# Three-stage attention and FFN pipeline on eight cores: the correction matmul moved behind the QKV matmuls, transposes into the deferred queue, epilogue units re-paced

## What was changed

In `emit_P1` the 24 projection matmuls now come first and open the accumulation; the transpose of the statistics, its copy and the correction matmuls are a new unit, `emit_P1c`, behind them. The transposes of four units lose `direct=True`, so they take their turn in the queue wherever their unit is deferred. In the steady steps the rotary unit `emit_P1b` is now added ahead of `emit_epiA1`, and the later units have other places. In the first two steps the unit that builds the FFN weights goes ahead of `head`.

```diff
--- before.py
+++ after.py
@@ -415,7 +415,7 @@
             for c in range(8):
                 P.add("pe", (lambda c_: lambda e: e.transpose(
                     t_ps[:, c_ * 128:(c_ + 1) * 128], ctxs[:, c_ * 128:(c_ + 1) * 128], eyeb[:]))(c),
-                    reads=ctx_deps + ["eyeb"], writes=(["t_ps"] if c in (0, 7) else []), direct=True)
+                    reads=ctx_deps + ["eyeb"], writes=(["t_ps"] if c in (0, 7) else []))
             P.add("dve", lambda e: e.tensor_copy(out=ctxt[:], in_=t_ps[:]),
                   reads=["t_ps"], writes=["ctxt"])
             P.wf_flag = True
@@ -483,27 +483,29 @@
                       reads=["x1f"], dsem="dbg", writes=["dbgchain"])
 
         def emit_P1(s, i, bx, first, skip_xt=False):
-            par = (s * NT + i) % 2
-            sr1 = srow1b if par else srow1
-            P.add("pe", (lambda s_: lambda e: e.transpose(t_ps[0:2, 0:128], s_[:], eyeb[:]))(sr1),
-                  reads=[f"srow1{par}", "eyeb"], writes=["t_ps"], direct=True)
-            P.add("dve", lambda e: e.tensor_copy(out=srt1[:], in_=t_ps[0:2, 0:128]),
-                  reads=["t_ps"], writes=["srt1"])
-            for nb in range(3):
-                P.add("pe", (lambda nb_: lambda e: e.matmul(
-                    qkv_ps[:, nb_ * 512:(nb_ + 1) * 512], srt1[:],
-                    corrq[:, nb_ * 512:(nb_ + 1) * 512], start=True, stop=False))(nb),
-                    reads=["srt1"] + (corrq_deps if first else []),
-                    writes=(["qkv"] if nb == 0 else []))
             for nb in range(3):
                 for c in range(8):
                     P.add("pe", (lambda nb_, c_: lambda e: e.matmul(
                         qkv_ps[:, nb_ * 512:(nb_ + 1) * 512],
                         xt[:, c_ * 128:(c_ + 1) * 128],
                         wqkv[:, c_ * 1536 + nb_ * 512: c_ * 1536 + (nb_ + 1) * 512],
-                        start=False, stop=(c_ == 7)))(nb, c),
+                        start=(c_ == 0), stop=False))(nb, c),
                         reads=["xt"] + (wq_deps if first else []),
-                        writes=(["qkv"] if (nb, c) == (2, 7) else []))
+                        writes=(["qkv"] if (nb, c) == (0, 0) else []))
+
+        def emit_P1c(s, i, bx, first):
+            par = (s * NT + i) % 2
+            sr1 = srow1b if par else srow1
+            P.add("pe", (lambda s_: lambda e: e.transpose(t_ps[0:2, 0:128], s_[:], eyeb[:]))(sr1),
+                  reads=[f"srow1{par}", "eyeb"], writes=["t_ps"])
+            P.add("dve", lambda e: e.tensor_copy(out=srt1[:], in_=t_ps[0:2, 0:128]),
+                  reads=["t_ps"], writes=["srt1"])
+            for nb in range(3):
+                P.add("pe", (lambda nb_: lambda e: e.matmul(
+                    qkv_ps[:, nb_ * 512:(nb_ + 1) * 512], srt1[:],
+                    corrq[:, nb_ * 512:(nb_ + 1) * 512], start=False, stop=True))(nb),
+                    reads=["srt1"] + (corrq_deps if first else []),
+                    writes=(["qkv"] if nb == 2 else []))
 
         def emit_P1b(s, i, bx, first):
             par = (s * NT + i) % 2
@@ -641,7 +643,7 @@
             for c in range(8):
                 P.add("pe", (lambda c_: lambda e: e.transpose(
                     t_ps[:, c_ * 128:(c_ + 1) * 128], x1b[:, c_ * 128:(c_ + 1) * 128], eyeb[:]))(c),
-                    reads=["x1b", "eyeb"], writes=(["t_ps"] if c in (0, 7) else []), direct=True)
+                    reads=["x1b", "eyeb"], writes=(["t_ps"] if c in (0, 7) else []))
             P.add("dve", lambda e: e.tensor_copy(out=x1t[:], in_=t_ps[:]),
                   reads=["t_ps"], writes=["x1t"])
             P.wf_flag = True
@@ -658,7 +660,7 @@
 
         def emit_epiB1b(p, first):
             P.add("pe", lambda e: e.transpose(t_ps[0:2, 0:128], srow2[:], eyeb[:]),
-                  reads=["srow2", "eyeb"], writes=["t_ps"], direct=True)
+                  reads=["srow2", "eyeb"], writes=["t_ps"])
             P.add("dve", lambda e: e.tensor_copy(out=srt2[:], in_=t_ps[0:2, 0:128]),
                   reads=["t_ps"], writes=["srt2"])
             P.wf_flag = True
@@ -841,35 +843,36 @@
                 u_p2a = (lambda cs_, ci_, c_: lambda: emit_P2a(cs_, ci_, c_ % 2))(cs, ci, c)
                 u_p2b = (lambda cs_, ci_, c_: lambda: emit_P2b(cs_, ci_, c_ % 2))(cs, ci, c)
                 u_p2c = (lambda cs_, ci_, c_: lambda: emit_P2c(cs_, ci_, c_ % 2))(cs, ci, c)
+                u_p1c = (lambda cs_, ci_, c_: lambda: emit_P1c(cs_, ci_, c_ % 2, first=(c_ == 0)))(cs, ci, c)
                 if c + 1 < ntiles:
                     Ptail.append((lambda g_: lambda: emit_LN1(g_))(c + 1))
                 if c == 0:
-                    bq = [(head, False, False), (wu[1], False, False), (wu[0], False, False),
-                          (u_p1, False, False), (u_p1b, False, False),
+                    bq = [(wu[1], False, False), (head, False, False), (wu[0], False, False),
+                          (u_p1, False, False), (u_p1c, False, False), (u_p1b, False, False),
                           (u_p2a, False, False), (u_p2b, False, False), (u_p2c, False, False)]
-                    pace = list(range(8))
+                    pace = list(range(9))
                     nb_flush = 0
                 elif c == 1:
-                    bq = [(head, False, False), (wu[2], False, False), (u_p1, False, False),
-                          (u_p1b, False, False), (u_p2a, False, False),
+                    bq = [(wu[2], False, False), (head, False, False), (u_p1, False, False),
+                          (u_p1c, False, False), (u_p1b, False, False), (u_p2a, False, False),
                           (u_p2b, False, False), (u_p2c, False, False), (wu[3], False, False)]
-                    pace = list(range(7)) + [20]
+                    pace = list(range(8)) + [20]
                     nb_flush = 0
                 elif ci == 0:
-                    bq = [(head, False, False), (u_p1, True, False),
+                    bq = [(head, False, False), (u_p1, True, False), (u_p1c, True, False),
                           (epis[0], True, False), (epis[1], True, True), (epis[2], True, False),
                           (epis[3], True, False), (epis[4], True, True)]
-                    pace = [0, 1, 2, int(.50 * s_), int(.60 * s_), int(.68 * s_), int(.76 * s_)]
+                    pace = [0, 1, 2, 3, int(.50 * s_), int(.60 * s_), int(.68 * s_), int(.76 * s_)]
                     Ptail = [u_p1b, u_p2a, u_p2b, u_p2c] + Ptail
                     nb_flush = len(bq)
                 else:
-                    bq = [(head, False, False), (u_p1, True, False), (epis[0], True, False),
-                          (u_p1b, True, False), (epis[1], True, True),
+                    bq = [(head, False, False), (u_p1, True, False), (u_p1c, True, False),
+                          (u_p1b, True, False), (epis[0], True, False), (epis[1], True, True),
                           (epis[2], True, False), (epis[3], True, False), (epis[4], True, True),
                           (u_p2a, True, True), (u_p2b, True, True), (u_p2c, True, False)]
-                    pace = [0, 1, 2, 3, int(.50 * s_), int(.60 * s_), int(.68 * s_),
-                            int(.76 * s_), int(.84 * s_), int(.90 * s_), int(.95 * s_)]
-                    nb_flush = 8
+                    pace = [0, 1, 2, 3, 4, int(.46 * s_), int(.56 * s_), int(.64 * s_),
+                            int(.70 * s_), int(.76 * s_), int(.84 * s_), int(.90 * s_)]
+                    nb_flush = 9
             else:
                 bq = [(u, True, True) for u in epis]
                 pace = list(range(len(bq)))
```

## The program it belongs to

```python
# x: (16, 2048, 1024); 16 query heads, 4 KV heads, head size 64
def _L0_attn_ref(x, Wq, bq, Wk, bk, Wv, bv, Wo, bo):
    q = (x @ Wq + bq).reshape(Bx, Tx, NH, HD).transpose(0, 2, 1, 3)
    k = (x @ Wk + bk).reshape(Bx, Tx, NKV, HD).transpose(0, 2, 1, 3)
    v = (x @ Wv + bv).reshape(Bx, Tx, NKV, HD).transpose(0, 2, 1, 3)
    q = _apply_rotary(q, freqs)
    k = _apply_rotary(k, freqs)
    ...
    attn = jax.nn.softmax(scores, axis=-1)      # causal
    ctx = jnp.einsum('bhqk,bhkd->bhqd', attn, v)
    return out @ Wo + bo
...
x = x + _layernorm(attn(_layernorm(x)))
x = x + _layernorm(ffn(_layernorm(x)))          # W_real, W_imag unfolded from G1, G2
```

## The kernel as it stood

| | before |
|---|---|
| time, median of 3 runs (us) | 2707.06 (2704.66 to 2707.35) |
| the profiled execution's own time (us) | 2706.14 |
| its span (us), slowest core | 2704.6 |
| TensorE matmul busy | 1571.3 us, 58% |
| VectorE busy | 954.7 us, 35% |
| ScalarE busy | 843.1 us, 31% |
| granted TensorE clock, die 0 and die 1 | 0.662, 0.662 |

### Profiler output for the unedited kernel

The page is one execution under the profiler, slowest core; times in us unless marked ns, Lnnn a source line. Parts: engine busy times, 40 slices in busy tenths (PEclk is TensorE's granted clock), DMA queues, the critical chain, the costliest instruction groups (busy, mean ns, idle before and its releaser), DMA issues.

```text
span 2704.6 us, 27830 instructions; the slowest of 8 cores (2693.9 to 2704.6 us)
## 1 busy us (share of the span) xinstructions
PE 1571.3 (58%) x8764; PEld 621.8 (23%) x8764; DVE 954.7 (35%) x1855; ACT 843.1 (31%) x1601; POOL 30.8 (1%) x62
## 2 busy tenths in 40 slices
PE   0220455566666675667675545566666756667665
PEld 0100122222222222222222222222222222222222
DVE  0220454444343333333224444444334333332322
ACT  0000122223323344434442112222333434344443
POOL 2000000000000000000000000000000000000000
PEclk9655666667666666767576666666666656666666
DMA  7101100000000000000000000000000000000000
GB/s 124 10 4 18 39 20 24 20 20 18 18 20 20 12 12 20 16 20 12 13 16 12 20 28 20 20 20 20 20 12 20 12 20 16 20 8 9 9 8 8
DMA packets 55241, 52.86 MB, mean 20 GB/s; under 512 B 38336, under 2 KB 40512, under 8 KB 55104
## 3 DMA queue, kind: packets, MB, share of 16 engines
q1 hardware_dynamic: 47408, 37.32, 4.4%
q0 software_dynamic: 7696, 13.76, 3.3%
HBM read 46.98 MB, written 17.83 MB: 24 GB/s over the span
## 4 chain that ended last, share of the span: by engine, by line
PE 42%; DVE 25%; issue 12%; ACT 12%; DMA 8%; DVEq 1%; SPq 1%; POOL 0%; ACTq 0%; POOLq 0%
PE wf_ps L756 9%; PE qkv_ps L500 9%; PE wf_ps L650 7%; PE c_ps L720 6%; PE c_ps L731 5%; ACT e_s L725 5%; ACT e_s L736 4%; DMA d2r<-wst 3%; DMA d2i<-wst 2%; DVE ctxs L774 2%; DVE rot L523 2%; PE qkv_ps L493 2%; DVE x1f L458 2%; DMA xb<-x 1%; PE t_ps L416 1%
## 5 line engine op out<-in xcount | busy, mean ns | idle before, releaser
L725 ACT ACTIVATE e_s<-c_ps,cbias 128x512 bf16<-128x512 f32 x544 | 372.0, 684 | 397.0 <-PE c_ps L720 263.4
L736 ACT ACTIVATE e_s<-c_ps,cbias 128x512 bf16<-128x512 f32 x544 | 371.6, 683 | 202.3 <-PE c_ps L731 197.2
L720 PE MATMUL c_ps<-qt_s,kt_s 64*128 64x512 bf16 x544 | 280.6, 516 | 127.8 <-ACT e_s L725 118.9
L731 PE MATMUL c_ps<-qt_s,kt_s 64*128 64x512 bf16 x544 | 281.9, 518 | 63.8 <-ACT e_s L736 61.1
L756 PE MATMUL wf_ps<-v_s,e_s 128*128 128x65 bf16 x4352 | 243.8, 232 | 72.0 <-DVE x2f L703 52.6
L500 PE MATMUL qkv_ps<-wqkv_s,xt_s 128*128 128x512 bf16 x768 | 254.5, 466 | 0.0
L756 PEld LDWEIGHTS wf_ps<-v_s,e_s 128*128 128x128 bf16 x4352 | 221.5, 123 | 106.5 <-issue 104.6
L650 PE MATMUL wf_ps<-wffn_s,x1t 128*128 128x512 bf16 x512 | 207.1, 556 | 60.2 <-DVE x1t L645 60.2
L769 DVE RECIPROCAL recipd<-wf_ps 128x8 f32<-128x8 f32 x64 | 13.3, 207 | 533.7 <-PE wf_ps L756 381.9
L774 DVE SCALAR_TENSOR_TENSOR ctxs<-wf_ps,recipd 128x256 bf16<-128x256 f32 x128 | 156.0, 1406 | 6.9
L642 PE MATMUL t_ps<-eyeb,x1b 128*128 128x128 bf16 x256 | 32.5, 308 | 213.6 <-DVE x1b L462 213.6
(11 more groups left out here) (130 smaller groups left out, 1272.7 us busy)
## 6 DMA issues: line engine op xcount, KB each, us to landing
xf<-x SPq DMA_DIRECT2D x32, 512.0 KB, 3.3
y<-x2f SPq DMA_DIRECT2D x32, 512.0 KB, 2.6
xb<-x POOLq DMA_DIRECT2D x32, 256.0 KB, 3.5
wqkv_s<-wqkv POOLq DMA_DIRECT2D x8, 384.0 KB, 15.2
wo_s<-wo POOLq DMA_DIRECT2D x8, 256.0 KB, 26.0
d2r<-wst SPq DMA_DIRECT2D x64, 8.0 KB, 1.5
d2i<-wst SPq DMA_DIRECT2D x64, 8.0 KB, 1.5
wffn_s<-d2r SPq DMA_DIRECT2D x8, 128.0 KB, 3.1
```

The costliest lines, as they stand in the source:

```text
L720: P.add("pe", (lambda j_, H2: lambda e: e.matmul(c_ps[:, 0:512], ktv[0:64, H2, j_], qt[gpar][0:64, 4 * H2 * 128:(4 * H2 + 4) * 128], start ...
L725: P.add("act", (lambda j_: lambda e: e.activation(out=esb[:, j_ * 1024:j_ * 1024 + 512], in_=c_ps[:, 0:512], func=AF.Exp, scale=0.125, bia ...
L731: P.add("pe", (lambda j_, H2: lambda e: e.matmul(c_ps[:, 512:1024], ktv[64:128, H2, j_], qt[gpar][64:128, 4 * H2 * 128:(4 * H2 + 4) * 128] ...
L736: P.add("act", (lambda j_: lambda e: e.activation(out=esb[:, j_ * 1024 + 512:(j_ + 1) * 1024], in_=c_ps[:, 512:1024], func=AF.Exp, scale=0 ...
```

## Expected

Where the change acts, a step was taken as bound by latency between TensorE and VectorE. 2707 + 200 (29 steps) - 22 (startup) = 2885 us, 8 in 10 between 2800 and 2950; slower 0.90.

## Measured

Change in run time: +6.4%.

The changed kernel takes 2880.5 us where the kernel before, on the same chip, takes 2707.2 us (2701.7 to 2714.1). The ratio is 1.064, 95% interval 1.062 to 1.066: slower by 6.4%. The profiled execution's span is 2878.9 us on the slowest core, with a granted clock of 0.658 on both dies.

What follows compares the result with a forecast made beforehand.

Steps and rivals of the forecast that it cites:

- What bounds a step: Steady step: latency between TensorE and VectorE, each in its own order; TensorE stood still 213.6 us for the epilogue's residual.
- The gain at the head: Step's head: projection starts once xt is there, some 4 us earlier; correction and its wait cost 2 to 3 us behind it.
- The loss: Steady step: rotary ahead of the copy to ctxt, so output projection follows rotary; 7.4 + 6.2 - 6.4 us.
- The second statistics transpose and the queue: Steady step: the second statistics transpose, no longer direct, adds about 1 us more a step.
- The clock: Steady step: a clock that falls in TensorE's stall may add some; no size given.
- The start: Startup: FFN weight chain can begin some 30 us earlier than 48.19, but beside the weight loads; counted as -22 us.
- the steps' loss: 29 steady steps: about 6 us each, about 1 more for the second statistics transpose; +200 us.
- The way to the other side: Beside the rotary: TensorE finds enough queued work, late copy costs under 2 us a step, ending at 2650 us; faster 0.08.

## Review

### Why the prediction was right

The kernel became 6.4% slower, 2707.2 to 2880.5 us, where 2885 us was forecast with a range of 2800 to 2950. The main cause is one swap in a list: in the steady steps VectorE now gets the 6.4 us of rotary embedding ahead of the 0.7 us copy that feeds the output projection, so TensorE's projection of one tile no longer runs beside VectorE's rotary of another. With that order put back alone, and all else of the change kept, the kernel took 2710.6 us beside 2710.9 before the change; with that order alone in the old kernel it took 2913.8 us. The mechanism was right; one term of its sum came right by luck, and two others missed by about as much in opposite directions.

**What bounds a step.** The prediction said that a step is bound by latency between TensorE and VectorE, and that what delays the epilogue's residual delays the step. Right: in the trace the output projection's statistics come 5.2 us later in a steady step, and the whole step ends 6.2 us later. That the projection's wait was only 1.9 us in all before the change was the sign to read: a row with no wait on a copy says how much room an order has, and what would fill that room can be read off the other engine's timeline.

**The gain at the head.** It was said that the projection could start as soon as `xt` is there, some 4 us earlier, of which 2 to 3 come back behind it. Measured, the projection starts 4.4 us earlier, and the rotary 2.2 us sooner in the mean, just above the 1 to 2 us that this leaves.

**The loss.** It was said that projection and rotary would run one after the other: 7.4 us until the projection starts, plus 6.2 us, less 6.4, so 7.2. Measured, the statistics stand 5.2 + 2.2 = 7.4 us further behind the rotary's start: 7.1 us until the projection starts, plus 6.6, less 6.3. TensorE waits 188.7 us for that copy, 5.9 us a tile. That 6.2 us for the projection came so near to 6.6 is luck. It was worked out as 16 matmuls of 387 ns, but their records overlap: the same row has 129.2 us busy for 32 tiles, 4.0 us each, and in most steps the projection with its bias took 4.4 us before the change. At that length the loss would have been about 5.2 us. Behind the stop it took 6.45 us in the mean, since its first half runs at the low clock, and that made up for the overcount. With half of the rotary moved behind the copy, 3.2 us, the kernel took 2793.5 us, and a step was 3.2 us longer than before the change instead of 6.2: the 3.0 us that came back go with the VectorE time taken from ahead of the copy, not with the mere fact of a stop. On the queue's order, the Trainium skill has in "PSUM — Partial Sum Buffer", section "Engine vs sequencer instructions", that the queues of ScalarE, VectorE and GpSimd are strictly first in, first out; the trace agrees, since in the step shown the context transposes were done by 1061.8 and the copy of them began only at 1067.22, behind the start of the rotary's last operation at 1066.82.

**The second statistics transpose and the queue.** About 1 us more a step was forecast for the statistics transpose of the FFN, which no longer passes the queue. What the trace has lies at the eight transposes of the residual: score units now run between them, and the copy to `x1t` comes 1.7 us later relative to the residual. But 1.0 us is back by the end of the epilogue; that the score units already done are the reason is likely and not shown. With all transposes direct again the kernel took 2871.2 us and its steps were 5.9 instead of 6.2 us longer. The forecast for this term was too high by about 0.7 us a step, some 18 to 20 us in all.

**The clock.** The prediction left open that a clock falling in the stop may add some. It does: the granted clock in the first half of the projection behind the stop is 0.50, and from its first matmul to its last bias matmul the projection takes 6.45 us in the mean of the steady steps, 4.7 before the change (with score units between its matmuls). As VectorE now waits for its end in every tile, these 2 us or so, an estimate from those lengths, are part of the 7.4 us of loss. With the order put back the clock falls too (463 ns a matmul, 5.5 us in the mean), and there it costs little: the projection runs beside the rotary, and VectorE waits for its end in 4 tiles of 32. With half of the rotary ahead the projection still takes 6.3 us, so what is left there, 3.2 us a step, may hold as much of the clock. No run isolates its share.

**The start.** 22 us were forecast. By the slowest cores' traces 7.3 came in the changed kernel and 7.8 in the kernel with this part alone, whose median was 11.0 us below that of the kernel before; in the mean over the eight cores the traces have 10.5 and 14.4 us. The mechanism was right, the size was not: the chain begins at 15.2 instead of 48.2 us, 33 us sooner, but beside the weight loads. The term that was too large is what is left of the head start: of the 33 us the 64 writes ate 20.9 (116.7 instead of 95.9 us), of which 16.7 on the first three, which took 8.0, 8.1 and 5.1 us beside the loads instead of 1.5 each. So 11 were left at the second half's first DMA, and the second half then took a little longer too (its 64 writes began 11.1 us sooner, the readback 10.0). This term missed by some 15 us, the steps' loss (200 forecast, 181.5 measured) by some 18 in the opposite direction, and the two nearly cancel: that the sum came within 5 us is luck.

**The way to the other side.** 2650 us was given for the case that TensorE finds enough work beside the rotary. It found 0.8 us of it in the 7 us from 1061 to 1068 in the step shown.

**The sum.** Forecast +200 - 22 = +178 us; measured by the traces 28 x 6.18 + 3.9 + 4.6 - 7.3 = +174 us. The step itself was forecast at 6 to 7 us and came to 6.2.

What stays open: the moved correction, the queued transposes and the new places together cost 0.6 us a step once the order is put back, 16 us, about what that kernel gains elsewhere by its trace (9.6 us at the start, 1.9 between the sequences, 3.6 at the end). Which of them it is was not taken apart; the moved correction was never tried alone. The old places of the later units, tried in the changed kernel, gave 2892.7 us, so the new places help by a little rather than harm. The share of the low clock in the loss is open too.

### What to carry to other kernels

Where several pipeline stages share one in-order engine, look for the short operation that another engine waits on, and keep it ahead of long work that nobody waits on soon: here 0.7 us placed behind 6.4 cost 6.2 us a step, 170 us in all, at the same work, some of it through the low clock in which the late projection starts. A row with almost no wait is not a row without meaning: it may be the overlap that holds the schedule together, and it is worth asking what the new order puts in front of its releaser. A slow stretch counts only where somebody waits for its end: the slow matmuls cost little beside the rotary and stood in the chain behind it. Durations of matmuls that overlap do not add up to the time they take; the busy time does. Tell an order from its neighbours by putting back that one alone, and then by moving half of the work.

### What the runs showed of the hardware that was not expected

Small DMAs on SyncE's queue are slow beside large loads. The DMA views of the first 60 us, with KB each and median us from issue to landing, show the same four transfers of 2 KB in the changed kernel (issued from 15 to 20 us, with the weights still loading) and in the kernel before (from 52 to 57 us, the weights all there):

```profile
avec<-ta SPq DMA_DIRECT2D x4, 2.0 KB, 5.9
```

```profile
avec<-ta SPq DMA_DIRECT2D x4, 2.0 KB, 1.7
```

5.9 instead of 1.7 us. The 8 KB writes behind them took 8.0, 8.1 and 5.1 us while the weights were loading and 1.5 us without. The Trainium skill, in "DMA: Bandwidth & Descriptors", section "Anatomy of one DMA — SWDGE (gpsimd) path", gives a fixed cost of about 2.0 us for any size, on GpSimd's path. The quiet transfers on SyncE's queue come near it with 1.7 us; the ones beside the weight loads took over three times as long. A chain of tiny transfers, each of which waits for the one before, is moved up under a load phase at a discount: 33 us of earlier start were worth 11 us at the end of the first half, and with this part alone 7.8 us on the slowest core and 11.0 us between the medians.

The clock can fall behind a short wait. With the order put back, TensorE waited 0.47 us for one copy and 0.94 us for the next within 4 us, after a stretch at a granted clock of 1.00, and the clock then stood at 0.54 from 998.6 to 1001.9. In 20 of the 28 steady steps of that kernel the projection took 5.7 us or more, in the other eight 4.4, with nearly the same waits in both.
